# Where and by which engine the transfers at the borders of a four-layer kernel's stages are issued

**Profile.** How to read it: one execution, slowest core, us unless ns; L and a number is a source line. 1 busy time by engine, 2 the same in 40 slices (tenths; PEclk the granted TensorE clock), 3 DMA queues, 4 the chain that set the end, 5 groups by cost and what they waited for, 6 DMA issues and landing times. The chain is left out here.

```text
span 2239.0 us, 30284 instructions
## 1 busy us (share of the span) xinstructions
PE 2062.7 (92%) x9701; PEld 1200.8 (54%) x9702; DVE 1165.9 (52%) x3020; ACT 719.3 (32%) x1202; POOL 415.8 (19%) x610
## 2 busy tenths in 40 slices
PE   7999999899879599999889799995999799999899
PEld 3444444455545366666544344443666577777644
DVE  1446355788646477777401255423333676676323
ACT  1111111345412156556500022210323355555410
POOL 1000000123325122222311122202443000000050
PEclk8999999999989699999999899997999799999999
DMA  7030110121138657777553246469544377777482
GB/s 288 0 117 0 57 57 0 57 89 57 57 115 185 148 97 127 120 128 124 143 196 130 81 131 206 124 216 285 157 142 140 73 125 126 131 128 126 134 277 89
DMA packets 144868, 278.89 MB, mean 125 GB/s; under 512 B 56973, under 2 KB 67350, under 8 KB 131895
## 3 DMA queue, kind: packets, MB, share of 16 engines
q1 hardware_dynamic: 132966, 243.65, 42.7%
q0 software_dynamic: 6560, 21.50, 3.7%
q10 hardware_dynamic: 5248, 12.59, 1.6%
HBM read 188.22 MB, written 85.26 MB: 122 GB/s over the span
## 5 line engine op out<-in xcount | busy, mean ns | idle before, releaser
L2015 ACT ACTIVATE g_PT<-g_pS 128x1024 f32<-128x1024 f32 (+1 forms) x192 | 166.0, 881 | 130.7 <-PE g_pS L2147 128.6
L2015 ACT ACTIVATE d_PT<-d_pS 128x1024 f32<-128x1024 f32 (+1 forms) x192 | 163.6, 881 | 126.2 <-PE d_pS L2144 125.9
L2066 DVE CUSTOM_DVE_ANT_0 g_MS<-g_pX,g_MASK 128x512 f32<-128x512 f32 (+1 forms) x256 | 152.4, 623 | 92.1 <-PE g_pX L2128 86.9
L2066 DVE CUSTOM_DVE_ANT_0 d_MS<-d_pX,d_MASK 128x512 f32<-128x512 f32 (+1 forms) x256 | 152.7, 623 | 74.3 <-PE d_pX L2128 69.8
L1810 PE MATMUL f_pA<-f_W,f_XT 128*128 128x512 f32 x384 | 175.8, 600 | 12.0 <-DMA f_RBIAS<-in_rbias 12.0
L2128 PE MATMUL d_pX<-d_KS,d_QS 96*128 96x256 f32 (+3 forms) x512 | 160.3, 378 | 24.6 <-DVEq L2058 16.4
L2128 PE MATMUL g_pX<-g_KS,g_QS 96*128 96x256 f32 (+3 forms) x512 | 162.1, 382 | 12.4 <-DVEq L2058 10.1
L2144 PE MATMUL g_pS<-g_QS,g_KS 104*128 104x256 f32 (+3 forms) x512 | 134.4, 341 | 2.8 <-DMA g_QS<-g_MR 2.4
L2038 POOL TENSOR_SCALAR_AFFINE_SELECT d_PT<-d_PT 128x512 f32<-128x512 f32 x128 | 81.5, 637 | 282.3 <-ACT d_PT L2015 282.2
L2128 PEld LDWEIGHTS d_pX<-d_KS,d_QS 96*128 96x128 f32 x512 | 85.3, 197 | 69.4 <-DVE d_MX L2066 29.7
L496 PE MATMUL a_pO<-a_MW,a_SG 128*128 128x512 f32 x256 | 119.8, 604 | 0.0
(11 more groups left out here) (391 smaller groups left out, 3567.8 us busy)
## 6 DMA issues: line engine op xcount, KB each, us to landing
d_QS<-c_q SPq DMA_DIRECT2D x64, 256.0 KB, 4.5
d_KS<-c_k SPq DMA_DIRECT2D x128, 128.0 KB, 5.7
g_QS<-f_q SPq DMA_DIRECT2D x64, 256.0 KB, 4.3
g_KS<-f_k SPq DMA_DIRECT2D x128, 128.0 KB, 5.6
m_W<-in_w SPq DMA_DIRECT2D x12, 1024.0 KB, 18.8
j_ys<-j_Y SPq DMA_DIRECT2D x48, 256.0 KB, 3.3
f_v<-f_V SPq DMA_DIRECT2D x4, 1088.0 KB, 4.6
g_V<-f_v SPq DMA_DIRECT2D x32, 136.0 KB, 2.9
```

The costliest lines, as they stand in the source:

```text
L2015: act.activation(PT[i % 2][:, heads[0]:heads[-1] + 1, OFF[j]:OFF[j] + N], scores_of(u), ACT.Exp, scale=SCALE).then_inc(exp_ready, 1)
L2066: dve.tensor_tensor_reduce(MS[:, u, 0:N], maxima_of(i * TOPS, u)[:, 0], MASK[:, S - N:S], 1.0, -BIG, ALU.add, ALU.max, MX[:, t, h:h + 1]). ...
```

**Timings so far.**

| | before |
|---|---|
| median of 3 executions | 2238.01 us (2237.86 to 2240.62) |
| the profiled execution's own time | 2240.66 us |
| its span | 2239.0 us |
| TensorE busy | 2062.7 us, 92% |
| VectorE busy | 1165.9 us, 52% |
| ScalarE busy | 719.3 us, 32% |
| GpSimd busy | 415.8 us, 19% |
| mean granted clock of TensorE | 0.953 |
| DMA queue of SyncE | 243.65 MB, 42.7% of 16 engines' span |
| DMA queue of ScalarE | 12.59 MB, 1.6% |

**Reference program.**

```python
# layer 2: causal attention, 32 query heads and 8 key heads of width 16, rotary positions
xn = _layernorm(x)
q, k, v = split(xn @ w_qkv)                  # q, k turned by _apply_rope
a = _softmax(causal(q @ k.T / sqrt(16))) @ v
attn = a @ w_o
# its feed-forward part: a linear layer whose output columns are switched on by clusters
p = _softmax((xn @ centroids.T) / 0.1)       # which of 64 clusters are ever above 0.01
sel = (max over rows of p > 0.01)[assignments]
x = x + attn + sel * (xn @ weight.T + bias)

# layer 3: causal attention with 32 heads, then 16 experts, 2 of them for each row
logits = xn @ router_w + router_b            # probabilities + router_bias choose groups, then experts
moe = sum over chosen e of gate[e] * ((_silu(xn @ ew1[e] + eb1[e]) * (xn @ ew2[e] + eb2[e])) @ ew3[e] + eb3[e])
x = x + attn3 + moe + shared_expert(xn)
```

**Change tried.**

- The loads of finish2 and finish3 leave SyncE's turn NGR-3, where they are issued all at once, and are issued by ScalarE in three parts at the ends of its turns NGR-4, NGR-3 and NGR-2. They wait there only for the stores of batch 0.
- finish2's first load of heads (O, batch 0) is one of them, with its buffer in Finish2; it was the first transfer of finish2 itself.
- The projection issues two stacks for the attention instead of `early` of them; the attention loads the other two of d itself, as it did for g. The constant rows are set ahead as before.
- In the attention, GpSimd sets the constant rows of both late buffers (g alone has any); VectorE set one of them before it released TensorE.
- The router's four tables move from the opening of the projection f to finish2, into tiles of Shared.
- In the projection c, VectorE makes the gate mask (AF) at its third tile of rows instead of at the opening.

```diff
...
@@ -1182,6 +1182,12 @@
         self.H = sb("H", [P, 2, 2, S])
+        self.router = router
+        self.WR = sb("WR", [P, KC, 2 * NE3])
+        self.RSEL = sb("RSEL", [P, NE3])
+        self.RB = sb("RB", [P, NE3])
+        self.RBIAS = sb("RBIAS", [P, NE3])
+        self.r_in = sem("r_in")
         self.stores = Stores(sem, True)
@@ -1189,6 +1195,13 @@
         self.h_stored = [sem("h_stored_even"), sem("h_stored_odd")]
+
+    def load_router(self, sp):
+        wr, rsel, rb, rbias = self.router
+        sp.dma_start(self.WR[:], wr).then_inc(self.r_in, 16)
+        sp.dma_start(self.RSEL[:], rsel).then_inc(self.r_in, 16)
+        sp.dma_start(self.RB[:], rb.partition_broadcast(P)).then_inc(self.r_in, 16)
+        sp.dma_start(self.RBIAS[:], rbias.partition_broadcast(P)).then_inc(self.r_in, 16)
@@ -1228,6 +1241,7 @@
     NBUF = 4
+    AHEAD = 2
     NL = 6
...
@@ -1449,11 +1459,6 @@
                 sp.dma_start(CI[:], cidx).then_inc(gate_in, 16)
-            if router:
-                sp.dma_start(WR[:], wr).then_inc(r_in, 16)
-                sp.dma_start(RSEL[:], rsel).then_inc(r_in, 16)
-                sp.dma_start(RB[:], rb.partition_broadcast(P)).then_inc(r_in, 16)
-                sp.dma_start(RBIAS[:], rbias.partition_broadcast(P)).then_inc(r_in, 16)
@@ -1500,7 +1505,7 @@
                 if entry and b == 2:
-                    for i in range(entry.early):
+                    for i in range(entry.AHEAD):
                         entry.load_stacks(sp, i, i, 0, i)
@@ -1705,10 +1710,6 @@
                 dve.memset(CP[:], 0.0).then_inc(chit_ready, 1)
-                dve.wait_ge(gate_in, 32)
-                dve.tensor_copy(AF[:], AI[:]).then_inc(asg_ready, 1)
-                dve.wait_ge(asg_ready, 1)
-                dve.tensor_scalar(AF[:], AF[:], CI[:], None, ALU.is_equal).then_inc(asg_ready, 1)
             for b in range(NB):
@@ -1719,6 +1720,11 @@
                         hits(b - 1)
+                    if gate and n == 2:
+                        dve.wait_ge(gate_in, 32)
+                        dve.tensor_copy(AF[:], AI[:]).then_inc(asg_ready, 1)
+                        dve.wait_ge(asg_ready, 1)
+                        dve.tensor_scalar(AF[:], AF[:], CI[:], None, ALU.is_equal).then_inc(asg_ready, 1)
                     rotation(n, 0)
@@ -1946,7 +1952,7 @@
         def _(sp):
-            for i in range(entry.early, NBUF):
+            for i in range(entry.AHEAD, NBUF):
                 entry.load_stacks(sp, i, i, 0, i)
@@ -1972,10 +1978,6 @@
                     store_o(sp, (i - 1) % 2, one, g)
-                if following and isinstance(n, int) and n == NGR - 3:
-                    for e in range(2):
-                        sp.wait_ge(o_stored[e], 16 * ((n + 1 - e) // 2))
-                    following.load(sp)
@@ -2018,6 +2020,10 @@
                         out_rows(n)
+                if following and isinstance(n, int) and n >= NGR - 4:
+                    for e in range(2):
+                        act.wait_ge(o_stored[e], 16 * NG // 2)
+                    following.load(act, n - NGR + 4)
@@ -2027,7 +2033,7 @@
         def _(pool):
-            for i in range(entry.early, NBUF, 2):
+            for i in range(entry.early, NBUF):
                 entry.set_query_rows(pool, i)
@@ -2050,9 +2056,6 @@
             dve.memset(pV[:], 0.0).then_inc(pv_set, 1)
-            for i in range(entry.early + 1, NBUF, 2):
-                entry.set_query_rows(dve, i)
-                entry.set_key_rows(dve, i)
             dve.wait_ge(c_in, 64)
@@ -2237,13 +2240,13 @@
-    def __init__(self, ctx, nc, x_in, xt_d, sel_d, wo, w2, b2, ident_d):
+    def __init__(self, ctx, nc, x_in, xt_d, sel_d, o_d, wo, w2, b2, ident_d):
         def sb(name, shape, dt=F32):
         self.x_v = x_in.rearrange("b (t p) d -> b p t d", p=P)
-        self.xt_d, self.sel_d, self.wo, self.w2, self.b2, self.ident_d = xt_d, sel_d, wo, w2, b2, ident_d
+        self.xt_d, self.sel_d, self.o_d, self.wo, self.w2, self.b2, self.ident_d = xt_d, sel_d, o_d, wo, w2, b2, ident_d
         self.ident = sb("ident", [P, P])
@@ -2251,21 +2254,30 @@
         self.XT = [sb("XT0", [P, KC, S])]
+        self.O = [sb("O0", [P, NT, D])]
         self.w_in = sem("w_in")
         self.loaded = [sem("loaded_even"), sem("loaded_odd")]
-
-    def load(self, sp):
-        sp.dma_start(self.ident[:], self.ident_d).then_inc(self.w_in, 16)
-        sp.dma_start(self.BB[:], self.b2.partition_broadcast(P)).then_inc(self.w_in, 16)
-        sp.dma_start(self.SB[:], self.sel_d.partition_broadcast(P)).then_inc(self.w_in, 16)
-        sp.dma_start(self.W[:], self.w2).then_inc(self.w_in, 16)
-        sp.dma_start(self.WO[:], self.wo).then_inc(self.w_in, 16)
-        self.load_rows(sp, 0)
+        self.o_loaded = [sem("o_loaded_even"), sem("o_loaded_odd")]
+
+    def load(self, eng, part):
+        if part == 0:
+            eng.dma_start(self.W[:], self.w2).then_inc(self.w_in, 16)
+            eng.dma_start(self.BB[:], self.b2.partition_broadcast(P)).then_inc(self.w_in, 16)
+            eng.dma_start(self.SB[:], self.sel_d.partition_broadcast(P)).then_inc(self.w_in, 16)
+        elif part == 1:
+            eng.dma_start(self.WO[:], self.wo).then_inc(self.w_in, 16)
+            eng.dma_start(self.ident[:], self.ident_d).then_inc(self.w_in, 16)
+        elif part == 2:
+            self.load_rows(eng, 0)
+            self.load_heads(eng, 0)
         sp.dma_start(self.X[b % 2][:], self.x_v[b]).then_inc(self.loaded[b % 2], 16)
+
+    def load_heads(self, sp, b):
+        sp.dma_start(self.O[b % 2][:], self.o_d[b].rearrange("p t g m -> p t (g m)")).then_inc(self.o_loaded[b % 2], 16)
...
@@ -2291,12 +2303,12 @@
         XT.append(sb("XT1", [P, KC, S]))
-        O = [sb(f"O{i}", [P, NT, D]) for i in range(2)]
+        O = front.O
+        O.append(sb("O1", [P, NT, D]))
         OT = sb("OT", [P, KC, S])
         pO = ps("pO", [P, NT, S])
-        w_ready, loaded = front.w_ready, front.loaded
-        o_loaded = [sem("o_loaded_even"), sem("o_loaded_odd")]
+        w_ready, loaded, o_loaded = front.w_ready, front.loaded, front.o_loaded
         ot_psum = sem("ot_psum")
@@ -2307,17 +2319,14 @@
         def _(sp):
-            def load_heads(b):
-                sp.dma_start(O[b % 2][:], o_d[b].rearrange("p t g m -> p t (g m)")).then_inc(o_loaded[b % 2], 16)
-
-            load_heads(0)
             front.load_rows(sp, 1)
-            load_heads(1)
+            front.load_heads(sp, 1)
             following.load_weights(sp)
+            shared.load_router(sp)
             for b in range(2, NB):
                 front.load_rows(sp, b)
-                load_heads(b)
+                front.load_heads(sp, b)
                 if b == 2:
@@ -2438,12 +2447,15 @@
-    def load(self, sp):
-        sp.dma_start(self.ident[:], self.ident_d).then_inc(self.w_in, 16)
-        sp.dma_start(self.WO[:], self.wo).then_inc(self.w_in, 16)
-        sp.dma_start(self.WD[:], self.ws[:, :, 2 * D:3 * D]).then_inc(self.w_in, 16)
-        sp.dma_start(self.EB3[:], self.eb3).then_inc(self.w_in, 16)
-        self.load_rows(sp, 0)
+    def load(self, eng, part):
+        if part == 0:
+            eng.dma_start(self.ident[:], self.ident_d).then_inc(self.w_in, 16)
+            eng.dma_start(self.WO[:], self.wo).then_inc(self.w_in, 16)
+        elif part == 1:
+            eng.dma_start(self.WD[:], self.ws[:, :, 2 * D:3 * D]).then_inc(self.w_in, 16)
+            eng.dma_start(self.EB3[:], self.eb3).then_inc(self.w_in, 16)
+        elif part == 2:
+            self.load_rows(eng, 0)
```

More of the change, by code:

```diff
@@ L1173, with __init__ @@
     WITH_ROWS = 2
-    def __init__(self, ctx, nc, xt_d, ws, hs_d, side):
+    def __init__(self, ctx, nc, xt_d, ws, hs_d, router, side):
         def sb(name, shape, dt=F32):
@@ L1386, in project @@
         if router:
[L1387 to L1391, removed]
+            GATES, CHOSEN = router
+            WR, RSEL, RB, RBIAS, r_in = shared.WR, shared.RSEL, shared.RB, shared.RBIAS, shared.r_in
             LT = sb("LT", [P, S])
@@ L1406, in project @@
             HOLD = sb("HOLD", [P, 1])
-            r_in = sem("r_in")
             pads_set = sem("pads_set")
@@ L2274, in prepare, with finish2 @@
         pool.tensor_tensor(self.BB[:], self.BB[:], self.SB[:], ALU.mult).then_inc(self.w_ready, 1)
-def finish2(nc, x_out, o_d, front, following):
+def finish2(nc, x_out, front, following, shared):
     with ExitStack() as ctx:
@@ L3182, in build @@
         project(nc, "c_", 1, scratch2, rows2, entry=entry, gate=(asg, cidx, sel))
-    front = Finish2(finish_held, nc, x2, scratch2[0], sel, wo2, w2, b2, ident2)
+    front = Finish2(finish_held, nc, x2, scratch2[0], sel, o2, wo2, w2, b2, ident2)
     attend(nc, "d_", 1, entry, o2, following=front, select=True)
@@ L3189, in build @@
     shared_held, rows_held, weights_held = ExitStack(), ExitStack(), ExitStack()
-    shared = Shared(shared_held, nc, scratch3[0], ws, hs, side="right")
```

(5 more changed lines are left out.)

**Forecast.** TensorE, busy 92% of the span, was taken as the bound, with only its waits at stage borders to win. Terms 4.9 + 4 + 3 + 6 + 5 = 22.9 us, less about 1, gave 22 us: 2216 us, range 2209 to 2225.

**Effect.** The kernel now needs 1.3% less time.

| | before | after |
|---|---|---|
| median | 2237.94 us | 2207.84 us (2204.57 to 2209.35) |
| ratio of the times | | 0.9874, 95% interval 0.9856 to 0.9891 |
| span of the profiled execution | 2239.0 us | 2204.7 us |
| TensorE busy | 2062.7 us | 2052.6 us |
| mean granted clock of TensorE | 0.953 | 0.963 |

By the ratio the change is worth 28.2 us (24.4 to 32.2) of 2237.94. The forecast was 22 us.

The account below looks back on a forecast made before the run.

Parts of the forecast that it names:

- The first heads of finish2: Out of the second layer's attention: loaded a stage earlier, they no longer keep TensorE waiting; about 4.9 us won.
- The router's tables: Into the third layer's projection: TensorE waits for them until 1268.09 though the stage opens at 1261.86; about 6 us won.
- The next wait that I had looked for, behind the first rotation: Third layer's projection: next batch's rows are issued 2 us earlier too, so the first rotation should not be the next wait.
- VectorE's two copies ahead of its release of TensorE: Into the last attention: copies of 2.28 and 2.80 us precede the release; GpSimd takes them, about 5 us won.
- Two stacks fewer on SyncE's queue: Into the second layer's attention: SyncE, stuck 12.47 us in one store issue, catches up before the last batch; about 3 us.
- wait for the late stacks: Second layer's attention: stacks loaded later aren't needed before some 20 maxima products are done, so no new wait expected.
- The ends of the two attentions: Last mask-row copy waits behind next-stage transfers; spreading these over three turns gives about 3 us, and 1 in the last attention.
- ScalarE's issues: Ends of the attentions: ScalarE's time for issuing the spread loads, a loss of about 1 us off the sum.
- The step that failed: Whole kernel: the change can only win TensorE's waits at the borders of stages, since no arithmetic is removed.
- The strongest way in which the forecast could have ended slower: Six mask-row copies late by 5 us each on ScalarE's queue, border gains lost: about 2246 us; slower given 0.03.

**Why the forecast had the right cause and too small a size.**

The kernel is faster because TensorE's waits at the borders of stages are shorter or gone, and because at the ends of the two attentions its products no longer run at the lower clock behind such a wait: 28.8 us of its stretches, where the ratio of the times gives 28.2. The bodies of the two attentions did not change: 329.9 and 329.9 us for d, 347.0 and 347.4 for g.

Point by point, as the forecast had them:

- **The first heads of finish2, 4.9 us.** The first product of finish2 came 4.4 us sooner behind the last score product. The load had been issued by the stage that needed it, and its landing stood between the barrier and TensorE.
- **The router's tables, 6 us.** 6.1 us: TensorE started 6.2 us behind the opening of the stage, now 0.2. The next wait that I had looked for, behind the first rotation, did not come.
- **VectorE's two copies ahead of its release of TensorE, 5 us.** 5.7 us. The copies measured 2.28 and 2.80 us, and a further 0.8 us went into the memset ahead of them and the gaps beside them: the clearing of PSUM began at 1744.05 us and TensorE at 1749.91; now the two lie 0.12 us apart.
- **Two stacks fewer on SyncE's queue, 3 us.** 2.9 us. With the stacks alone moved in the kernel before, the stretch from the end of the projection's products to the attention's first was 16.6 us instead of 19.5; with them put back into the changed kernel it was 19.8. A third kernel with four stacks ahead had 21.1. No wait for the late stacks appeared.
- **The ends of the two attentions, 4 us, less 1 us for ScalarE's issues.** This is the term that was mis-sized: 9.7 us, 6.1 in d and 3.6 in g. With it alone in the kernel before, the time fell by 7.2 us (3.8 to 10.5); with it undone in the changed kernel, the ends were 8.8 us longer and the time, by its ratio, 5.6 us.

The first three were not undone one by one. With only the ends of the attentions changed, all three stood as before (13.3, 41.7 and 11.5 us for their stretches, against 8.9, 35.4 and 5.8 with the whole change), and each wait was ended by the very transfer or copy that the change moves. That is how each is told from the others.

The step that failed is the one that the forecast opens with, that only waits can be won since no arithmetic is removed. It priced these ends by the wait for the mask rows alone. The windows from the last maxima product to the last score product show both parts. Before, at the end of d and of g (start and end, length, busy time of each engine with its instructions, TensorE first, then the granted clock, the DMA share and GB/s):

```profile
1095.09:1118.01 22.92, 16.45 (x116) 8.92 (x115) 2.46 (x9) 11.78 (x15) 10.55 (x12) 0.78 0.67 225
2096.86:2118.49 21.63, 18.81 (x138) 12.80 (x137) 2.46 (x9) 11.67 (x15) 0.00 (x0) 0.84 0.68 229
```

After:

```profile
1086.39:1103.22 16.83, 14.07 (x116) 7.79 (x115) 2.46 (x9) 11.57 (x15) 9.80 (x11) 1.00 0.68 215
2067.21:2085.19 17.98, 15.92 (x138) 10.93 (x137) 2.46 (x9) 11.41 (x15) 0.00 (x0) 1.00 0.63 198
```

The same 116 and 138 products took TensorE 2.4 and 2.9 us less, 5.3 us that the forecast had at nothing. Its idle time fell from 6.5 to 2.8 us in d and from 2.8 to 2.1 in g, 4.5 us in all, against the 3 that the forecast's 4 less 1 come to. In g the wait of 2.4 us is gone, but 1.4 us of it came back as waits for ScalarE's exponentials.

Windows of the kernel before at the end of d show where the clock was low:

```profile
1095.00:1105.00 10.00, 7.60 (x65) 4.54 (x63) 2.46 (x8) 6.82 (x9) 3.13 (x6) 1.00 0.47 133
1105.00:1110.00 5.00, 1.31 (x3) 1.12 (x4) 0.00 (x0) 0.00 (x0) 0.12 (x1) 0.52 1.02 356
1110.00:1117.00 7.00, 6.68 (x42) 2.57 (x41) 0.00 (x0) 3.98 (x5) 6.36 (x6) 0.61 0.80 293
1117.00:1122.70 5.70, 4.16 (x46) 2.17 (x44) 1.36 (x4) 2.40 (x4) 2.30 (x4) 1.00 0.10 23
```

TensorE waited inside the second window, with the DMA engines at their full share. In it and for the 7 us behind it the granted clock was 0.52 and 0.61, means of stretches at TensorE's two levels of 1.2 and 2.4 GHz. The same group after the change:

```profile
1086.00:1096.00 10.00, 8.81 (x70) 5.18 (x68) 2.76 (x8) 6.73 (x9) 2.95 (x6) 1.00 0.47 135
1096.00:1101.00 5.00, 3.48 (x27) 1.44 (x30) 0.00 (x0) 3.45 (x4) 5.00 (x5) 1.00 0.87 287
1101.00:1108.10 7.10, 5.45 (x68) 3.04 (x58) 1.36 (x4) 2.82 (x4) 4.12 (x6) 1.00 0.78 280
```

The DMA engines are nearly as busy in these windows, and as busy over the whole end (0.67 before, 0.68 after), and the clock stays at 1.00. Set against each other, the 32 value products of the last but one group took 3.56 us before and 2.35 us after:

```profile
1112.94 3.56 PE L2170 MATMUL d_pV<-d_PT,d_V 128*17 128x512 f32 x32
```

```profile
1099.37 2.35 PE L2173 MATMUL d_pV<-d_PT,d_V 128*17 128x512 f32 x32
```

And the window of the kernel before behind the shorter wait at the end of g:

```profile
2108.00:2118.00 10.00, 9.37 (x57) 6.15 (x58) 0.00 (x0) 4.34 (x6) 0.00 (x0) 0.66 0.71 266
```

The forecast's loss to ScalarE's issues was about right: with SyncE issuing the same parts at the same turns, the ends of d and g were 0.8 and 1.1 us shorter. In that kernel the end of d is 6.9 us shorter than before and that of g 4.7, so each wait, of 4.9 and of 2.4 us, had cost about 2 us beyond its length. That is less than the 2.4 and 2.9 us by which the products are shorter, since TensorE now waits somewhat more for ScalarE. That the clock fell because of the wait was read from traces with and without it and not tried by itself; no kernel kept the wait and held the clock. With the loads issued all at once again the wait came back and the clock behind it was at its lower level, 0.50 from 1093.6 to 1100.2 us, so the two went together there as well.

Why the copy of the mask rows no longer waits is settled in part. With the same three parts at the same turns on SyncE's queue the kernel took 2205.2 us, as the changed one; with all parts at once on SyncE's queue 2212.7 us, and on ScalarE's 2226.9. So it is the placing over three turns, not ScalarE's queue. But the placing does two things: it puts gaps between the parts, and it fixes which of them stand ahead of the last copy. These are the changed kernel's issues of the first load of the second part, of d's last copy of mask rows, and of the first load of the third part:

```profile
1087.45 0.33 ACTq L2269 DMA_DIRECT2D e_WO<-in_wo  x1
...
1091.02 0.71 ACTq L2000 DMA_DIRECT2D d_QS<-d_MR  x1
...
1095.36 0.33 ACTq L2276 DMA_DIRECT2D e_XT<-c_xt  x1
```

The third part, the largest with 3 of the 5.6 MB, is issued behind the last copy, and so never competes with one; the same holds for g. Whether the gaps between the parts or this order is what frees the copy was not tried: no kernel issued everything behind the last copy, or spread all of it ahead. The Trainium skill, page "DMA: Bandwidth & Descriptors", section "Issuing engines are not separate DMA queues", says that transfers started by different engines run on the same 16 DMA engines and interleave; by that, a copy of 64 KB on one queue is not shielded from 5.6 MB on another, and the traces agree: in d, TensorE waited 4.3 us for the copy with all loads at once on SyncE's queue, and 6.3 us with them on ScalarE's.

The strongest way in which the forecast could have ended slower, the copies standing behind the loads on ScalarE's own queue, did not happen with the three parts. With all parts at once on that queue two thirds of the gain were lost, and the copy was one of two causes: in d TensorE waited 6.3 us for it and another 4.3 us for ScalarE, which was held by its own eight issues.

**What to carry to other kernels.**

A stage's opening is worth a look at each engine: what is the last thing before TensorE's first product, and could it have been issued or computed a stage earlier, or by an engine on which nobody waits. Spread bulk loads for the next stage over several turns, away from a small transfer that the present stage waits for, and put the largest behind the last such transfer. Spread so, the queue mattered little (2205.2 and 2207.8 us); in one burst it mattered much (2212.7 us on SyncE's, 2226.9 on ScalarE's). Price a wait of TensorE of some microseconds from the products behind it too: here waits of 4.9 and 2.4 us each cost about 2 us more than their length, in products at the lower clock.

**What was unexpected of the hardware.**

- Much of what VectorE's two copies cost seems to have been waiting for GpSimd, which made the same two copies for another buffer at the same time. GpSimd's were, before:

```profile
1743.88 1.88 POOL L1267 CAST g_QS<-g_PICK 32x2048 fp32r<-32x2048 f32 x1 [17.80 <-POOLq L44]
...
1745.82 2.77 POOL L1272 CAST g_KS<-g_PICK 40x2048 fp32r<-40x2048 f32 x1
```

  VectorE's ran from 1744.56 to 1746.84 us and from 1746.87 to 1749.67. Taken as if only one of the two engines could copy at a time, all four add up: GpSimd until 1745.76; VectorE until 1746.84, 1.08 us; GpSimd until 1748.59, 1.75 us; VectorE until 1749.67, 1.08 us. By that estimate 2.9 of VectorE's 5.1 us were waiting. After the change, with VectorE's copies gone, each of GpSimd's four took 1.89 us, against the 1.75 of this working. The Trainium skill, page "SBUF — State Buffer", section "Who interferes with whom", says that VectorE's copies and casts can take the pair of ports that it shares with GpSimd; then whichever issues first holds the pair for the whole instruction, and the other is blocked. The traces agree, to within 0.15 us for GpSimd; VectorE's copies without GpSimd's beside them are in no run.
- The issue of a store stood for 12.47 us on SyncE (13.04 and 14.42 in two other kernels) behind 24 loads of stacks, and for 0.61 behind 12.
- The first 620 to 628 us, of code that is the same in all eight kernels, ended at times between 619.9 and 628.2 us. That is more than any single border of this change, so single borders were read from their own stretch and not from the time of the kernel. The three kernels whose openings are those of before stand at 625.4 to 628.2, the other five at 619.9 to 625.8. With one trace each, that the two groups differ only by chance is not shown; but the time won by the ratio, 28.2 us, leaves little room beside the 28.8 us of the borders.
